# Softmax scores of an attention stage: two VectorE passes with a ScalarE scaling between them, and a new order of the steps

## What was changed

The third pass of the scores on VectorE (the maximum) is taken together with the addition of beta, in one `tensor_tensor_reduce` that also turns the sign; the multiplication by the reciprocal deviation goes to ScalarE as a step of its own, `scale`; the exponential takes -1 as its scale. So `scores` is now three steps: `scores` (VectorE), `scale` (ScalarE), `shift` (VectorE). A one-element memset stands ahead of each `tensor_tensor_reduce`. The list of steps is put in a new order.

```diff
+                elif what == "scale":
+                    act.wait_ge(s_rss, b * BT + t + 1)
+                    act.wait_ge(s_z1, b * BT + t + 1)
+                    nc.scalar.activation(z[:, t % 2, :], z[:, t % 2, :], ACT.Copy, scale=rs_s[:, t % 2:t % 2 + 1]
+                                         ).then_inc(s_zs, 1)
                 elif what == "exp":
                     act.wait_ge(s_nmx, b * BT + t + 1)
                     nc.scalar.activation(z[:, t % 2, :], z[:, t % 2, :], ACT.Exp, bias=nmx[:, t % 2:t % 2 + 1],
-                                         accum_out=esum[:, t % 2:t % 2 + 1]).then_inc(s_exp, 1)
+                                         scale=-1.0, accum_out=esum[:, t % 2:t % 2 + 1]).then_inc(s_exp, 1)
...
                     V.scalar_tensor_tensor(out=zt, in0=simp[:, i, :], scalar=mv_s[:, i, 0:1], in1=gam[:, :],
                                            op0=ALU.subtract, op1=ALU.mult).then_inc(s_z1, 1)
-                    dve.wait_ge(s_rss, b * BT + t + 1)
-                    dve.wait_ge(s_z1, b * BT + t + 1)
-                    step(V.scalar_tensor_tensor(out=zt, in0=zt, scalar=rs_s[:, i:i + 1], in1=bet[:, :],
-                                                op0=ALU.mult, op1=ALU.add))
-                    V.tensor_reduce(nmx[:, i:i + 1], zt, AX.X, ALU.max, negate=True).then_inc(s_nmx, 1)
+                elif what == "shift":
+                    dve.wait_ge(s_zs, b * BT + t + 1)
+                    V.memset(scaled[:, i:i + 1], 0.0)
+                    zt = z[:, i, :]
+                    V.tensor_tensor_reduce(out=zt, in0=zt, in1=bet[:, :], scale=-1.0, scalar=MOST, op0=ALU.add,
+                                           op1=ALU.min, accum_out=nmx[:, i:i + 1]).then_inc(s_nmx, 1)
...
-UNIT_STEPS = [("sim", 0, 2), ("scores", 0, 0), ("exp", 0, 0), ("choices", 0, 0), ("ranks", 0, 0), ("scores", 0, 1),
-              ("places", 0, 0), ("x1", 0, 0), ("ctxT", 1, 0), ("stats", 0, 2), ("x2", 0, 0), ("exp", 0, 1),
-              ("sim", 0, 3), ("kvT", 1, 0), ("turn2", 0, 0), ("xstats", 1, 0), ("x1", 0, 1), ("norm", 1, 0),
-              ("kv", 1, 0), ("norm", 1, 1), ("logits", 0, 0), ("turn1", 1, 0), ("norm", 1, 2), ("turn1", 1, 1),
-              ("turn1", 1, 2), ("norm", 1, 3), ("turn1", 1, 3), ("scores", 0, 2), ("stats", 0, 3), ("x2", 0, 1),
-              ("exp", 0, 2), ("outA", 1, 0), ("turn2", 0, 1), ("outB", 1, 0), ("scores", 0, 3), ("x1", 0, 2),
-              ("logits", 0, 1), ("exp", 0, 3), ("sim", 1, 0), ("x1", 0, 3), ("sim", 1, 1), ("x2", 0, 2),
-              ("stats", 1, 0), ("x2", 0, 3), ("stats", 1, 1), ("turn2", 0, 2), ("turn2", 0, 3), ("logits", 0, 2),
-              ("logits", 0, 3)]
+UNIT_STEPS = [("sim", 0, 2), ("scores", 0, 0), ("scale", 0, 0), ("choices", 0, 0), ("ranks", 0, 0), ("scores", 0, 1),
+              ("scale", 0, 1), ("shift", 0, 0), ("exp", 0, 0), ("places", 0, 0), ("shift", 0, 1), ("x1", 0, 0),
+              ("ctxT", 1, 0), ("stats", 0, 2), ("x2", 0, 0), ("exp", 0, 1), ("sim", 0, 3), ("kvT", 1, 0),
+              ("turn2", 0, 0), ("xstats", 1, 0), ("x1", 0, 1), ("norm", 1, 0), ("kv", 1, 0), ("norm", 1, 1),
+              ("logits", 0, 0), ("turn1", 1, 0), ("norm", 1, 2), ("turn1", 1, 1), ("turn1", 1, 2), ("norm", 1, 3),
+              ("turn1", 1, 3), ("scores", 0, 2), ("scale", 0, 2), ("stats", 0, 3), ("shift", 0, 2), ("x2", 0, 1),
+              ("exp", 0, 2), ("scores", 0, 3), ("scale", 0, 3), ("outA", 1, 0), ("turn2", 0, 1), ("x1", 0, 2),
+              ("shift", 0, 3), ("exp", 0, 3), ("outB", 1, 0), ("logits", 0, 1), ("x2", 0, 2), ("sim", 1, 0),
+              ("x1", 0, 3), ("sim", 1, 1), ("turn2", 0, 2), ("logits", 0, 2), ("stats", 1, 0), ("x2", 0, 3),
+              ("stats", 1, 1), ("turn2", 0, 3), ("logits", 0, 3)]
```

More of the change, by code:

```diff
@@ L112 @@
 SIM_SCALE = 1024 ** -0.5
+MOST = 3e38
 class Chain:
@@ L183, in attend_and_route @@
         esum = sb("esum", [P, 2])
+        scaled = sb("scaled", [P, 2])
         rsum = sb("rsum", [P, 2])
@@ L238, in attend_and_route @@
         s_z1 = sem("s_z1")
+        s_zs = sem("s_zs")
         s_nmx = sem("s_nmx")
@@ L870 @@
 POOL_STEPS = UNITS + 2 * BT
-DV_PRE = sum(what in ("scores", "x1") for what, t in PROLOGUE)
-DV_STEPS = 2 * BT + 1 + 3 + 5 + 1 + 5 + 2 + 2 + 1 + 4 + 1
+DV_PRE = sum(what == "x1" for what, t in PROLOGUE)
+DV_STEPS = BT + 1 + 3 + 5 + 1 + 5 + 2 + 2 + 1 + 4 + 1
 def experts(nc, w1, w3, w2, out, x2_rows, table, meta, raw13, s_raw13):
```

## The program it belongs to

```python
# x: (4, 1024, 1024), ctx: (4, 1024, 256); everything is fp32
kv  = ctx @ W_k.T + b_k
out = einsum('bij,bjd->bid', layernorm(x), kv)
sim = einsum('bid,bjd->bij', out, kv) * 1024 ** -0.5
sim = (sim - mean(sim)) * rsqrt(var(sim) + 1e-6) * ln_gamma + ln_beta
x   = x + softmax(sim)
logits = layernorm(x) @ gate_w            # the router: top 2 of 8 experts
x   = x + experts(layernorm(x), logits)   # w1, w3: 1024 x 3584, w2: 3584 x 1024
```

## Baseline

| what | value |
|---|---|
| time, median of 3 runs (lowest, highest) | 7591.11 us (7589.6, 7594.91) |
| the profiled execution's own time, its span | 7587.3 us, 7585.8 us |
| mean granted clock of TensorE | 0.982 |
| busy over the span: PE, DVE, ACT, POOL | 97%, 67%, 38%, 12% |
| 240 to 300 us, busy us of 60: PE, DVE, ACT; clock | 58.90, 45.06, 19.88; 0.94 |
| 300 to 360 us, the same | 49.48, 48.23, 16.34; 0.83 |
| L622 DVE z<-simp,mv_s,gam, first pass, x32 | mean 1263 ns |
| L626 DVE z<-z,rs_s,bet, second pass, x32 | mean 1284 ns |
| L558 ACT z<-z,nmx, the exponential, x32 | mean 1148 ns |

### Its profile

One profiled execution on the slowest core, in us unless ns is written; L12 is line 12 of the kernel. 1 busy time (PEld: TensorE's weight loads), 2 busy tenths in 40 slices (PEclk: granted clock), 3 DMA queues, 4 the chain that ended last, 5 costly groups with the idle time before them and its releaser, 6 DMA issues.

```text
span 7585.8 us, 144634 instructions
## 1 busy us (share of the span) xinstructions
PE 7325.8 (97%) x45405; PEld 6552.6 (86%) x45406; DVE 5056.1 (67%) x8039; ACT 2893.4 (38%) x4883; POOL 944.3 (12%) x1347
## 2 busy tenths in 40 slices
PE   8968999999999999999999999999999999999998
PEld 4547887888889999888779999988878999999998
DVE  6767776677666665577666775577666666567655
ACT  2314334433443334333443334433353334433343
POOL 2331010100110010100111001100111001110011
PEclk9879999999999999999999999999999999999999
DMA  3323446544664446544564446644565445644465
GB/s 119 108 97 133 162 170 207 184 165 167 203 194 143 150 147 198 168 153 157 189 200 158 151 146 198 177 152 156 179 202 166 151 146 185 189 147 145 152 199 166
DMA packets 684160, 1247.58 MB, mean 164 GB/s; under 512 B 50561, under 2 KB 286481, under 8 KB 683921
## 3 DMA queue, kind: packets, MB, share of 16 engines
q1 hardware_dynamic: 584240, 935.24, 37.3%
q0 software_dynamic: 99680, 310.10, 12.5%
HBM read 841.86 MB, written 405.38 MB: 164 GB/s over the span
## 4 chain that ended last, share of the span: by engine, by line
PE 88%; issue 2%; DVE 1%; ACT 1%; DMA 1%; DVEq 0%; POOL 0%; SPq 0%; ACTq 0%; POOLq 0%
PE pair L1776 59%; PE pair L1814 28%; DMA raw<-hd 1%; DVE wl L1373 1%; ACT sums L1129 1%; PE pair L1895 0%; DVE sums L1642 0%; PE pair L1913 0%; ACT wh L1129 0%; DVE sil L1376 0%; DVE xl L1373 0%; DMA part<-x_rows,id_g 0%; SPq L1064 0%; DVE hid L1642 0%; POOL out_x L2031 0%
## 5 line engine op out<-in xcount | busy, mean ns | idle before, releaser
L1776 PE MATMUL pair<-xh,wh 128*128 128x272 f32 (+2 forms) x9408 | 2501.6, 320 | 45.6 <-issue 19.4
L1776 PE MATMUL pair<-xh,wl 128*128 128x272 f32 (+2 forms) x9408 | 2505.7, 321 | 1.6 <-issue 1.6
L1776 PE MATMUL pair<-xl,wh 128*128 128x272 f32 (+2 forms) x9408 | 2504.3, 320 | 0.0
L1373 DVE TENSOR_TENSOR wl<-raw,wh 128x512 fp32r<-128x512 f32 (+1 forms) x1875 | 1275.2, 700 | 938.9 <-ACT wh L1129 937.6
L1776 PEld LDWEIGHTS pair<-xh,wh 128*128 128x128 f32 x9408 | 1562.7, 189 | 171.4 <-issue 38.0
L1776 PEld LDWEIGHTS pair<-xh,wl 128*128 128x128 f32 x9408 | 1561.0, 189 | 129.3 <-issue 1.9
L1776 PEld LDWEIGHTS pair<-xl,wh 128*128 128x128 f32 x9408 | 1557.9, 189 | 124.3
L1129 ACT ACTIVATE wh<-raw 128x512 fp32r<-128x512 f32 (+1 forms) x1875 | 1148.2, 635 | 1342.6 <-PE pair L1776 652.0
L1814 PE MATMUL pair<-wl,wh 128*128 128x272 f32 (+2 forms) x4704 | 1253.2, 320 | 3.9 <-issue 3.9
L1814 PE MATMUL pair<-wh,wl 128*128 128x272 f32 (+2 forms) x4704 | 1252.9, 320 | 0.3 <-issue 0.3
L1814 PE MATMUL pair<-wh 128*128 128x272 f32 (+2 forms) x4704 | 1148.1, 325 | 48.6 <-DVE wl L1373 19.9
(11 more groups left out here) (258 smaller groups left out, 5501.5 us busy)
## 6 DMA issues: line engine op xcount, KB each, us to landing
raw<-in_L_ffn_w SPq DMA_DIRECT2D x226, 1024.0 KB, 7.2
raw<-hd SPq DMA_DIRECT2D x720, 272.0 KB, 3.6
hd<-hid SPq DMA_DIRECT2D x112, 1088.0 KB, 4.4
hd<-sil SPq DMA_DIRECT2D x112, 816.0 KB, 6.8
raw<-w2s SPq DMA_DIRECT2D x256, 256.0 KB, 3.3
w2v<-in_L_ffn_w POOLq DMA_DIRECT2D x113, 512.0 KB, 3.5
xg<-in_L_ffn_w POOLq DMA_DIRECT2D x113, 512.0 KB, 4.8
w2s<-w2v POOLq DMA_DIRECT2D x112, 512.0 KB, 5.2
```

The costliest lines, as they stand in the source:

```text
L1373: return V.tensor_tensor(out, a, b, ALU.subtract)
L1776: mm = pe.matmul(to[:, c, 0:hi - lo], entry(w, e)[:, ks], x[:, e, k, lo:hi], start=begin and k == 0 and i == 0, stop=k == KH - 1 and i == ...
```

## Expected

In the attention stage, PE was taken to bound unit 1 and VectorE's chain unit 0. Saved VectorE work gains nothing, the order costs 8 us, last unit and prologue return 3 to 4: +4, 7595 us, range 7577 to 7611.

## Timing with the edit

The kernel needs nearly the same time, 0.20% more.

The changed kernel took 7608.35 us (median of 10 runs, 7601.64 to 7612.98), the kernel before 7590.97 us in the ten runs beside it (7582.43 to 7600.9). The ratio is 1.0020, with a 95% interval of 1.0011 to 1.0029: slower by 8 to 22 us. VectorE's busy time fell by 43 us all the same, from 5056.1 to 5013.0 us, and PE's rose by 21.5 us, from 7325.8 to 7347.3 us, on the same number of matmuls.

The account below looks back on a forecast made before the run.

Parts of the forecast that it names:

- the likeliest outcome, within 0.2%: Whole kernel: the time stays within 0.2% of the kernel before; chance 0.62.
- the least likely, slower by more: Whole kernel: the time rises by over 0.2%; chance 0.18.
- each tile's logits wait about 0.9 us for their copies: PE's tail: each pair of logits follows its own turn and waits for ScalarE's copies, 1.8 us a unit.
- a way for the change to gain, by 3 us a unit: Logits and sims: split logits keep the clock up, some 3 us a unit back, about 7572 us; no separate chance.
- VectorE's wait for the scatters: Unit 0, with the routing: this 1.41 us wait takes up most of the 1.8 us loss, leaving 0.4.
- VectorE's saved pass gains nothing in the routing units: Unit 0: time saved ahead of `choices` becomes idle time; 3.8 us of passes stand behind it instead of 3.9; gain none.
- The prices of the new steps: Attention stage: new VectorE pass priced as the old second one, 1.28 us; ScalarE's scaling as the exponential, 1.15 us.
- PE's 18.9 us of waits for x2: Unit 0: PE waits 6.25 us for the first x2, behind VectorE; the total was read as three of these.
- The 3 to 4 us that the last unit and the prologue were to give back: Prologue and last unit, which has no products beside it: 3 to 4 us come off the added time.
- +8 us from the order: PE's tail over all batches: logits' waits for copies, about 2.2 us a batch, 8 us in all.

## Looking back

### Why the forecast had the mechanism and not the size

The changed kernel took 7608.35 us, 17 us more than before in the medians; the forecast was +4 us, to 7595 us, with a range of 7577 to 7611 us. The time lies in the range, but 3 us from its top, and the ratio of 1.0020 (1.0011 to 1.0029) on the border between the likeliest outcome, within 0.2%, and the least likely, slower by more. That it fell inside is owed to the width of the range more than to the sum.

**The main cause** is one step of the list: PE's logits of tile 2 (the router's small products) stand between the turns of tile 2 and those of tile 3 (the transposes whose results ScalarE copies for the logits), where both tiles' turns ran together before. With that step alone moved in the old kernel, its time went up by 0.23% (0.14 to 0.32%) and the end of the attention stage from 512.3 to 531.3 us; with that step alone moved back in the changed kernel, the end went from 525.2 back to 506.9 us and the time to 0.12% below that of before. The same 18 to 19 us either way, and the medians say no less: 20 us in the old kernel, and in the changed one the step from 0.12% below the kernel before to 0.20% above it. The rest of the change, the new passes with the rest of the order, takes 5.4 us off the stage.

**The forecast let each tile's logits wait about 0.9 us for their copies, 1.8 us a unit: right in kind, and the wait well sized.** PE waits twice 0.69 to 0.74 us at each unit's end, some 1.5 us, where it had none there; over the stage its waits for these copies rose from 4.2 to 16.5 us. The old order had the next turns under ScalarE's copies; in the changed kernel the two copies of a tile take 1.08 to 1.09 us at the unit's end shown above, and no other work of PE's stands between a tile's turns and its logits.

**What the term left out is the clock, and this is the step that failed.** The forecast took the clock only as a way for the change to gain, by 3 us a unit, and put its cost at nothing. It went the other way. Six units take 18.4 us more with the split than in the kernel that differs from the changed one by this step alone (374.10 against 355.68 us), 3.1 us a unit: 10.3 us of it is PE standing idle (41.2 against 30.9 us), 8.1 us is PE busy for longer with the same work (332.9 against 324.8 us), at a mean granted clock of 0.87 instead of 0.89. At the six unit ends the granted clock was 0.50 for about 51 us instead of 38, read from one execution of each; in the old kernel the same step took it from 31 to 51 us. Most of the slower work is logits: at a unit's end in the changed kernel, sixteen took 3.58 us at a granted clock of 0.50 and 1.95 at 1.00, and all 512 took 82.6 us, 73.9 without the split and 71.3 in the kernel before. The similarities behind them gave back 3.2 to 3.3 us of that, so the logits' own growth overstates the price of the clock.

**Where a stretch at half clock falls matters too.** In a routing unit VectorE's routing waits for the last logits (6.08 us in the changed kernel at the unit's end shown above); there they were done 2.7 us later after the first turn than before, while the similarities behind them were done only 1.7 us later.

In the kernel before, the clock fell both with PE idle and with PE busy. Inside its wait of 6.25 us for the first x2 (301.48 to 307.73 us, PE busy for 0.00 us) the granted clock was 1.00 up to 305.00 us and 0.53 in the mean of the rest; at the unit's end shown above it fell in the middle of the logits though PE counted as busy without a gap. Whether the two waits or the order of turns and logits draws out the stretches at half clock was not tried.

**In the routing unit the forecast let VectorE's wait for the scatters take most of the loss up: half right.** That wait, 3.1 us over the stage before, is gone. But the routing starts 3.2 us later, not 1.8: from the first of the last turns to its first VectorE instruction it is now 9.3 us (287.33 to 296.62), and was 6.1 us (283.32 to 289.46), and of the three routing units the third had no such wait to give: they grew by 4.4 us together, 0.5, 0.9 and 3.0, where the forecast had 0.4 each.

**That VectorE's saved pass gains nothing in the routing units held with the split in place.** The new order with the three old passes took 195.0 us for the three routing units and 179.7 for the three with the context's products, the changed kernel 194.6 and 179.6. VectorE's 43 us came back as waiting, as forecast: for the last logits it stood 18.5 us instead of 7.0, for the similarities 92.1 instead of 28.8, and only the 42.1 us of waiting for the exponentials went away. Without the split the routing units took 185.4 us against 190.2 before, a gain of 4.7 us from the new passes and the rest of the order together; no run parts the two, nor says how much of it is the vanished wait for the scatters. The prices of the new steps were near: 1.22 us for the pass where 1.28 was put, 1.15 for the scaling. One reading was loose: PE's 18.9 us of waits for x2 are four, of 3.0, 4.6, 6.3 and 5.0 us, and not three of 6.25; nothing in the sum used it.

**The 3 to 4 us that the last unit and the prologue were to give back are not shown.** The last unit took 0.3 us more. With the split put alone into the old kernel it grew by 7.0 us: there the last turns start 4.6 us after their x2 is done, queued behind logits at a granted clock of 0.50; the new passes and the rest of the order took 6.7 of this back. The start of unit 1 came 2.7 us sooner, but in the five other kernels it lies anywhere from 80.4 to 82.4 us, also 2 us sooner with the old passes, so that much can't be put down to the change.

**The sum.** Forecast were +8 us from the order and -3 to -4 from the last unit and the prologue. Measured in the attention stage are +11.0 us in the three units with the context's products, +4.4 in the three routing units, +0.3 in the last and -2.7 ahead of unit 1, 12.9 us together; the medians of the whole kernel differ by 17 us (8 to 22). The experts' part runs the same code in all kernels; from the mark to the end it took 7073.5 us in the profiled execution of before and 7085.7 to 7091.6 us in those of the five others. So one pair of profiled executions (25.6 us apart) overstates the change, and the 4 us between 12.9 and 17 lie within what single runs of one kernel scatter by (18 us for the kernel before).

### What to carry to other kernels

Where each engine takes its steps in the order of a shared list, as here, ask of every move in that list what stood between a producer and the consumer that waits for its copy: here the next tile's turns hid ScalarE's copying, and one moved step bared 0.69 to 0.74 us of it twice a unit. Where the trace shows TensorE's clock falling near by, price the move at more than the new waits, by what the same matmuls take at either clock level (here 1.95 us at 1.00 and 3.58 us at 0.50 for sixteen logits), and count what stands behind them too: over six units the split cost 10.3 us of idle time and 8.1 us of slower matmuls, and the logits taken alone would have said 8.7. And work taken off an engine that waits for another is only worth something once the wait behind it is followed to its end; test order and arithmetic apart, because the good part (5.4 us off the stage) was hidden by the bad one.

### What the runs showed of the hardware

- The `tensor_tensor_reduce` ran here as a custom VectorE instruction of 1.22 us for 128x1024 in fp32, plus 0.08 us for the accumulator's read and 0.06 us for the memset ahead of it: the instruction itself took less than the 1.28 us of the `scalar_tensor_tensor` that it replaced, with the minimum included.
- Sixteen logits products (128x8) took 1.85 to 1.95 us at a granted clock of 1.00 and 3.58 us at 0.50, 0.12 and 0.22 us each: these products with eight columns, each with its own weight load, took 1.8 to 1.9 times as long at 0.50.
- In the kernel before, the clock fell from 1.00 to 0.50 at about 407.5 us while PE was busy for 6.20 of the 6.20 us around it, on turns and logits.
